# A graph network on one core: 4 KB of descriptor memory per partition in place of 16 KB

## The chip, the core and the metric

The kernel runs on one core of a Trainium2 chip. Five engines work side by side, each with its own list of instructions: PE (TensorE, matrix products), DVE (VectorE), ACT (ScalarE), POOL (GpSimd) and SP (SyncE, which here only issues transfers). They hand work to each other over semaphores. SBUF is the on-chip memory of 128 partitions, PSUM holds PE's sums, and DRAM is reached by DMA transfers, which any of SP, ACT and POOL can issue.

The metric is device time in microseconds, the median of several runs; less is better.

## What is computed

Four graph layers on 3125 nodes of 128 features with 50,000 edges, each followed by a residual sum and a normalization. The edges are sorted by their target node (`dst`).

```python
x = _layernorm(x + _L0_gnn_ref(...))   # edge MLP, mean over each node's edges, node MLP
x = _layernorm(x + _L1_gnn_ref(...))   # two attention layers: softmax over each node's edges
x = _layernorm(x + _L2_gnn_ref(...))   # three layers of h @ Ws + mean(h[edge_src]) @ Wn + b
x = _layernorm(x + _L3_gnn_ref(...))   # softmax per feature over each node's edges, then one product
```

All of them need, for each edge, the row of its source node: `x[row]`, `h[src]`, `h[edge_src]`, `node_feats[src]`. These reads by index are the gathers that this document is about.

## The kernel before

The node features are kept as 26 tiles of 128 nodes. There are seven passes over the edges, in this order: mlp, gat1, gat2, sage0, sage1, sage2, pool. Ahead of each pass the rows that it needs are written to a table in DRAM (`table_mlp`, `table_gat1` and so on; the profile calls both attention tables `table_gat` and the three of sage `table_sage`). Then POOL fetches rows of that table by index.

One gather is one `indirect_dma_start` of POOL: 128 edges' rows, one row for each partition, with the indices in a column of `src_idx` or `src_block`. A row is 128 to 256 floats wide, by pass: 256 in mlp and sage1, 132 and 129 in gat1 and gat2, 128 in the others. A gather in mlp or sage takes a block of 128 consecutive edges, 391 blocks in all; in gat1, gat2 and pool it takes a step of a grid in which no step crosses from one tile of nodes to the next, 416 steps in all. That makes 391 + 416 + 416 + 3 x 391 + 416 = 2812 gathers.

Steps are handled in groups of four (`G`). The gathered rows land in rings in SBUF: 12 or 13 groups for mlp and sage (`RING_GROUPS`, filled by `gather_blocks`, line 532), 96 steps for the attention passes (`GAT_RING`, `gather_steps`, line 545), two groups for pool (`gather_pass`, line 518). POOL's instructions are the gathers and nothing else after a few constants; it waits for a table to be written, and, once a ring has been filled, for a group to be read before it overwrites it. Everything else follows behind: ACT makes one-hot matrices (line 1060), PE multiplies them with the gathered rows to sum them by target node (line 869 and 874 in sage, 664 to 673 in mlp, 775 in the attention passes, 801 reads the rows in pool), DVE adds and scans (line 1292 among others).

## Time and profile before

| | |
|---|---|
| median of 3 runs | 4355.46 us (4354.88 to 4362.7) |
| profiled execution | 4357.39 us, of which the span from first to last instruction is 4355.6 |
| POOL busy | 2741.0 us (63%), 2818 instructions |
| PE busy | 2469.4 us (57%), weight loads beside it 2035.8 |
| DVE busy | 2123.7 us (49%) |
| ACT busy | 2097.5 us (48%) |
| moved by DMA | 360.55 MB, mean 83 GB/s |

The busy share of an engine is a mean over stages that have different limits. The chain that ended last says which engine's work, or which wait, set the end: it is followed back from the last instruction, at each step to what released it. "issue" in it is time in which an engine waited for nothing that the profile shows. A row of a line gives its instructions' number, their busy time and the mean of one, or the shortest, median and longest; PEclk is the share of TensorE's full clock that was granted.

### The profile page before, as it was taken

The page shows a single profiled execution, that of the slowest core. Times are in us where ns is not written, and L with a number is a line of the kernel's source. Part 1 is how long each engine was busy: PE and PEld are TensorE (multiplying, and loading weights), DVE is VectorE, ACT ScalarE, POOL GpSimd, SP SyncE. Part 2 cuts the span into 40 slices and gives each one's busy share as a digit, 9 for nine tenths or more (in the row PEclk, how much of TensorE's full clock was granted, in tenths as well). Part 3 has the DMA queues.
Part 4 walks back from the last instruction along what each step waited for, and adds up shares of the span by engine and source line. Part 5 has one row for each costly group of instructions (what it writes and reads, how often), then busy time and mean ns, then how long its engine had stood idle before and what let it go on. Part 6 is the DMA issues. An engine that isn't in the chain of part 4 may idle for free.

```text
span 4355.6 us, 53110 instructions
## 1 busy us (share of the span) xinstructions
PE 2469.4 (57%) x12670; PEld 2035.8 (47%) x12670; DVE 2123.7 (49%) x5069; ACT 2097.5 (48%) x4649; POOL 2741.0 (63%) x2818
## 2 busy tenths in 40 slices
PE   6777774445443444534444755557444437777774
PEld 4666643344432444423333655555333336555553
DVE  5888854456563555540000222221000049999998
ACT  2888853244342334343343544332434417777773
POOL 4777704777717777537777377771777746666661
PEclk9999996555565555555555877788555559999997
DMA  5555503334313334212222233331222223333331
GB/s 180 152 160 161 159 17 72 77 84 84 80 35 83 79 79 81 56 42 53 53 53 52 79 106 105 106 105 28 53 53 53 53 61 100 97 96 97 96 97 34
DMA packets 303591, 360.55 MB, mean 83 GB/s; under 512 B 71579, under 2 KB 244560, under 8 KB 303024
## 3 DMA queue, kind: packets, MB, share of 16 engines
q0 software_dynamic: 102496, 236.78, 21.7%
q1 hardware_dynamic: 198198, 116.08, 10.4%
q10 hardware_dynamic: 2684, 5.18, 0.4%
q8 instruction: 94, 1.54, 0.1%
q14 instruction: 119, 0.97, 0.1%
HBM read 340.45 MB, written 17.32 MB: 82 GB/s over the span
## 4 chain that ended last, share of the span: by engine, by line
POOL 39%; issue 22%; DVE 20%; PE 12%; DMA 3%; DVEq 3%; ACT 1%; ACTq 0%; SPq 0%
POOL big L532 26%; POOL big L545 13%; DVE big L1292 5%; PE ps L664 4%; DVE w_run L1595 2%; DVE h_sb L1320 2%; PE ps L588 2%; PE ps L602 1%; DVE ps L1312 1%; DMA big<-table_gat,src_idx 1%; DVE big L1615 1%; PE ps L775 1%; PE ps L869 1%; PE ps L800 1%; DVEq L1292 1%
## 5 line engine op out<-in xcount | busy, mean ns | idle before, releaser
L532 POOL DMA_INDIRECT big<-table_sage,src_block x1173 | 1107.5, 944 | 592.7 <-issue 353.8
L545 POOL DMA_INDIRECT big<-table_gat,src_idx x832 | 785.6, 944 | 491.0 <-issue 246.0
L1292 DVE TENSOR_TENSOR big<-big,ps 128x257 f32 (+3 forms) x1664 | 586.4, 352 | 171.5 <-issue 21.4
L518 POOL DMA_INDIRECT rows<-table_pool,src_idx x416 | 476.3, 1145 | 266.8 <-PE ps L801 120.0
L532 POOL DMA_INDIRECT big<-table_mlp,src_block x391 | 370.7, 948 | 172.4 <-issue 116.1
L1060 ACT ACTIVATE rows<-iota,dst_rel 128x128 f32<-128x128 f32 x768 | 243.6, 387 | 262.3 <-PE ps L869 174.5
L869 PE MATMUL ps<-big,rows 128*128 x864 | 197.4, 401 | 255.7 <-DMA big<-table_sage,src_block 254.0
L1292 DVE TENSOR_TENSOR y_sb<-y_sb,ps 128x128 f32 x416 | 119.6, 287 | 419.4 <-PE ps L874 374.6
L869 PEld LDWEIGHTS ps<-big,rows 128*128 128x128 f32 x864 | 170.5, 294 | 282.2 <-issue 282.1
L664 PE MATMUL ps<-w_sb,ea_sb 128*128 128x256 f32 x832 | 211.2, 398 | 124.7 <-DVE h_sb L1320 111.6
L1075 ACT ACTIVATE chain<-chain 4x4 f32<-4x4 f32 (+1 forms) x24 | 7.1, 295 | 531.6 <-DVE y_sb L1506 531.6
L824 PE MATMUL ps<-y_sb,onehot 128*128 128x256 f32 x832 | 225.4, 394 | 61.1 <-DVE big L1292 58.8
L800 PE MATMUL ps<-ea_sb,ident 128*128 128x128 f32 x832 | 172.2, 289 | 148.6 <-DVE y_sb L1583 103.3
L1757 DVE TENSOR_SCALAR big<-ps,w_sb 128x416 f32<-128x416 f32 x16 | 10.4, 651 | 474.5 <-PE ps L886 474.5
L664 PEld LDWEIGHTS ps<-w_sb,ea_sb 128*128 128x128 f32 x832 | 152.6, 193 | 182.7 <-DVE h_sb L1320 152.6
L1784 DVE TENSOR_TENSOR y_sb<-ps,r_sb 128x512 f32<-128x512 f32 (+1 forms) x7 | 4.6, 653 | 476.3 <-PE ps L894 476.3
L775 PE MATMUL ps<-y_sb,rows 128*128 128x136 f32 (+1 forms) x672 | 167.2, 425 | 91.5 <-DVE y_sb L1540 91.3
L735 PE MATMUL ps<-ident,y_sb 128*128 128x128 f32 (+1 forms) x26 | 11.3, 435 | 348.2 <-DVE y_sb L1467 348.2
L800 PEld LDWEIGHTS ps<-ea_sb,ident 128*128 128x128 f32 x832 | 127.7, 194 | 171.6 <-issue 102.6
L673 PE MATMUL ps<-h_sb,onehot 128*128 128x257 f32 x832 | 199.9, 383 | 3.5 <-DVE big L1292 3.5
L824 PEld LDWEIGHTS ps<-y_sb,onehot 128*128 128x128 f32 x832 | 142.5, 191 | 113.5 <-DVE big L1292 98.3
L775 PEld LDWEIGHTS ps<-y_sb,rows 128*128 128x128 f32 x672 | 143.0, 310 | 104.9 <-DVE y_sb L1540 104.6
(300 smaller groups left out, 6487.3 us busy)
## 6 DMA issues: line engine op xcount, KB each, us to landing
ea_sb<-in_ea_blocks SPq DMA_DIRECT2D x832, 64.0 KB
ea_sb<-rel_rows SPq DMA_DIRECT2D x208, 128.0 KB
big<-table_sage,src_block POOLq DMA_INDIRECT x1173, 2.6
big<-table_gat,src_idx POOLq DMA_INDIRECT x832
big<-neg_rows SPq DMA_DIRECT2D x104, 128.0 KB, 3.3
rows<-table_pool,src_idx POOLq DMA_INDIRECT x416
big<-table_mlp,src_block POOLq DMA_INDIRECT x391
w_sb<-in_wpack ACTq DMA_DIRECT2D x1, 2374.0 KB, 13.1
```

Source lines behind the costliest of these rows:

```text
L518: pool.indirect_dma_start(to[g % 2][:, j, 0:ROW[k]], None, table[k], bass.IndirectOffsetOnAxis(src_idx[:, step:step + 1], 0)).then_inc(loa ...
L532: pool.indirect_dma_start(ring[:, (block + RING_FIRST[k]) % (n * G), :], None, table[k], bass.IndirectOffsetOnAxis(src_block[:, block:bloc ...
L545: pool.indirect_dma_start(ring[:, step % GAT_RING, :], None, table[k], bass.IndirectOffsetOnAxis(src_idx[:, step:step + 1], 0))\
L588: mm = pe.matmul(to, act[:, pick(t)], w, start=(n == 0), stop=(n == len(terms) - 1 and bias is None))
L664: mm = pe.matmul(pre(g % 2)[:, j, :], ea_sb[:, g % 2, j, :], weight("W1a", 1), start=True, stop=True)
L673: mm = pe.matmul(ps[:, 4 + j, 0:SUMS["mlp"]], onehot[:, g % 2, j, :], elus[:, g % 2, j, :], start=True, stop=True)
L775: mm = pe.matmul(sums_bank(g, j, width), onehot_of(k, g)[:, j, :], weighted[:, g % 2, j, 0:width], start=True, stop=True)
L800: pe.matmul(to, ident[:, :], ea_sb[:, b, j, :], start=True, stop=False)
L824: mm = pe.matmul(ps[:, 6 + j // 2, (j % 2) * 256:(j % 2) * 256 + width], onehot[:, b, j, :], turned[:, b, j, 0:width], start=True, stop=True)
L869: mm = pe.matmul(to, onehot_of(k, g)[:, j, :], row(j, 0), start=False, stop=False, skip_group_check=True)
L1060: ins = act.activation(onehot_of(k, g)[:, j, :], iota[:, 0:P], ACT.Square, bias=dst_rel[:, g * G + j:g * G + j + 1], scale=-1.0)
L1292: dve.tensor_tensor(to, to, bank_of(j), ALU.add).then_inc(accumulated, 1)
```

## The change

One argument is added to the call that makes the program object. It sets the memory for the descriptors of POOL's gathers to 4096 bytes per partition; without it 16,384 are set aside.

```diff
-    nc = _bacc.Bacc("TRN2", target_bir_lowering=False, num_devices=1)
+    nc = _bacc.Bacc("TRN2", target_bir_lowering=False, num_devices=1, dynamic_dma_scratch_size=4096)
```

No other line differs.

## Rows read from the trace of the kernel before

**Rows 1.** The page's chain that ended last, by engine and by line.

```profile
POOL 39%; issue 22%; DVE 20%; PE 12%; DMA 3%; DVEq 3%; ACT 1%; ACTq 0%; SPq 0%
POOL big L532 26%; POOL big L545 13%; DVE big L1292 5%; PE ps L664 4%; DVE w_run L1595 2%; DVE h_sb L1320 2%; PE ps L588 2%; PE ps L602 1%; DVE ps L1312 1%; DMA big<-table_gat,src_idx 1%; DVE big L1615 1%; PE ps L775 1%; PE ps L869 1%; PE ps L800 1%; DVEq L1292 1%
```

**Rows 2.** Busy time by stage: gat1, sage0, sage2, pool.

```profile
core 0: us, PE busy (x) PEld busy (x) DVE busy (x) ACT busy (x) POOL busy (x), PEclk, DMA share, GB/s
...
699.00:1283.00 584.00, 265.92 (x1480) 234.37 (x1481) 325.24 (x1073) 208.02 (x547) 392.81 (x416) 0.56 0.35 74
...
1896.00:2405.00 509.00, 242.97 (x904) 192.87 (x904) 18.81 (x34) 209.72 (x527) 368.89 (x391) 0.53 0.21 54
...
3035.00:3561.00 526.00, 224.76 (x941) 197.32 (x939) 28.48 (x65) 205.71 (x515) 367.86 (x390) 0.54 0.19 49
3561.00:4281.00 720.00, 529.11 (x3293) 414.83 (x3294) 707.32 (x1139) 524.49 (x1032) 476.33 (x416) 0.98 0.38 97
```

**Rows 3.** Waits of POOL: line, releaser, us in total, times, longest us.

```profile
POOL big L532 <- issue: 469.9, 1542, 0.3
POOL big L545 <- issue: 246.0, 807, 0.3
...
POOL rows L518 <- PE ps L801: 120.0, 97, 1.3
```

**Rows 4.** Line 532: shortest, median, longest in ns; then issue to landing.

```profile
L532 POOL DMA_INDIRECT big<-table_sage,src_block x1173: 938/944/961, 1904.7 to 3520.5; - x196
L532 POOL DMA_INDIRECT big<-table_mlp,src_block x391: 940/946/1326, 41.0 to 543.5; - x196
...
DMA to landing us min/median/max: 2.4/2.6/3.7
```

**Rows 5.** Line 545, the same view.

```profile
L545 POOL DMA_INDIRECT big<-table_gat,src_idx x832: 938/944/1074, 699.5 to 1820.2; - x167
```

**Rows 6.** The chain in sage1: start us, us, what.

```profile
2647.10 0.95 POOL big L532
2648.35 2.69 DMA big<-table_sage,src_block
2651.21 1.61 PE ps L869 x8
2652.81 1.72 PE ps L874 x8
2654.59 0.94 POOL big L532
```

**Rows 7.** The page's costliest groups: busy us, mean ns, idle before.

```profile
L532 POOL DMA_INDIRECT big<-table_sage,src_block x1173 | 1107.5, 944 | 592.7 <-issue 353.8
L545 POOL DMA_INDIRECT big<-table_gat,src_idx x832 | 785.6, 944 | 491.0 <-issue 246.0
...
L532 POOL DMA_INDIRECT big<-table_mlp,src_block x391 | 370.7, 948 | 172.4 <-issue 116.1
```

**Rows 8.** POOL in order of time, mlp pass: start us, us, idle before it.

```profile
40.98 1.10 POOL L532 DMA_INDIRECT big<-table_mlp,src_block  x1 [39.60 <-DVE src_idx L1239]
42.39 0.95 POOL L532 DMA_INDIRECT big<-table_mlp,src_block  x1 [0.30 <-issue]
43.64 0.95 POOL L532 DMA_INDIRECT big<-table_mlp,src_block  x1 [0.30 <-issue]
...
67.40 1.11 POOL L532 DMA_INDIRECT big<-table_mlp,src_block  x1 [0.30 <-issue]
68.82 1.11 POOL L532 DMA_INDIRECT big<-table_mlp,src_block  x1 [0.30 <-issue]
70.23 1.33 POOL L532 DMA_INDIRECT big<-table_mlp,src_block  x1 [0.30 <-issue]
71.86 1.10 POOL L532 DMA_INDIRECT big<-table_mlp,src_block  x1 [0.30 <-issue]
```

## The prediction

> **What bounds the kernel now.** I read four views, in this order. First the chain that ended last, by engine and by line [rows 1]: POOL has 39% of the span and "issue" 22%, and the lines behind them are the two that issue gathers, L532 and L545. So three fifths of the time is POOL issuing one gather after another. Then the stages [rows 2]: in gat1, sage0 and sage2 no engine but POOL is busy for more than two thirds of the stage, and the 391 gathers of sage0 take 368.9 us of POOL. In the pool stage the picture turns: DVE is busy 707.32 of 720 us.
>
> Third, what POOL itself waits for [rows 3]. Between two gathers of L532 there are 469.9 us of "issue" in 1542 pieces, 305 ns each, and none is longer than 0.3 us; L545 has 246.0 us in 807 pieces, again 305 ns and none longer. Nothing in these passes has POOL waiting for a place to put a descriptor. Fourth, one gather [rows 4, 5]: 944 ns in the middle, 938 to 961 over all 1173 of the sage passes. With 305 ns in between, a gather starts every 1.249 us. It lands 2.6 us after its issue, 3.7 at the latest [rows 4]. So two gathers are on their way at a time, three at the worst (3.7 / 1.249 = 2.96).
>
> How the pace reaches the end: in sage1 the chain goes from gather to gather, then over a landing of 2.69 us to the matmuls at L869 and L874, and so on [rows 6]. A gather that takes 1 ns longer therefore costs 1 ns each time it is on the path, and up to 1173 + 832 + 391 = 2396 of them are (I count the mlp pass in full, which is on the safe side). The 416 of the pool stage are not: POOL waits there 97 times, 120.0 us, for PE to read a buffer [rows 3], so each of them could take 0.29 us more (120.0 / 416) before anything is late, and behind that stands DVE.
>
> **The change part by part.** It edits no instruction: no gather, wait, DMA or queue is added, removed or moved. Three things can follow from it.
>
> *The memory is gone round more often.* The trace shows that it is gone round already. 2812 gathers of 128 rows are 359,936 rows; 16 KB in each of 128 partitions are at most 2,097,152 bytes, or 5.8 per row, which can't hold where a row comes from and where it goes. So places have been used again and again in this run, and with a quarter of the memory that happens four times as often. What does one such turn cost? In the waits between gathers nothing [rows 3]. In the gathers themselves I bound it by all that is above the ordinary: busy time less count times median [rows 4, 5, 7]. mlp: 370.7 - 391 x 0.946 = 0.8 us; gat: 785.6 - 832 x 0.944 = 0.2; sage: 1107.5 - 1173 x 0.944 = 0.2. That is 1.2 us for the whole kernel, were every unusual gather a turn. Four times as many turns then add at most 3 x 1.2 = 3.6 us. The other end is nothing, and that is what I take, for most of the excess has a place of its own: four gathers of 1.10 to 1.33 us in a row at 67.40 to 71.86 us [rows 8], which is no regular turn, while the sage passes, with three times as many gathers as mlp, show 0.2.
>
> *POOL might wait for a place.* It does if what is issued and not yet landed no longer fits. At most three gathers are under way [rows 4], so the memory has to hold four. In 4 KB of each of 128 partitions, 512 KB, four gathers of 128 rows may use 1024 bytes a row, as much as the widest row itself; if only 16 partitions carry it, 128 bytes a row, and if only one does, 8. So it is enough unless nearly all partitions are left out. Cost: 0. The price if I am wrong is under the rivals.
>
> The Trainium skill gives a size for this: "DMA: Bandwidth & Descriptors" (Terms, The descriptor swizzle, SWDGE vs HWDGE vs iDMA) has 16-byte descriptors, rings of 16 partitions for each direction, and nine descriptors per DMA engine for a transfer to 128 partitions. By that, as an estimate, 4 KB hold 28 gathers and 16 KB hold 113, and the sum is 0 as well.
>
> *Fewer descriptors are kept.* If POOL looked through what it has written before each gather, a smaller memory would make it faster. The start of the kernel tests this, since nothing has been written yet: the second and third gather take 0.95 us with 0.30 before them [rows 8], the medians later 944 and 946 [rows 4, 5]. No gain from an empty memory, so none from a smaller one: 0, with the 2 ns between the passes' medians as the uncertainty, 2396 x 2 ns = 4.8 us to the good side.
>
> *The layout.* If the tiles of SBUF lie behind this memory, all of them move 12 KB down. The gathers of the sage passes write in turn into 52 places, up to 53 KB apart in a partition, and stay within 938 to 961 ns and 2.4 to 3.7 us to land [rows 4]; the place does not matter to them. For the other engines I take nothing too: in the paced passes they wait for gathers, and in the pool stage, where DVE has 13 us to spare in 720 [rows 2], a loss would show in full, so there is no cover, only no reason for a loss.
>
> Sum: 0, with ends -4.8 and +3.6 us. The profiled execution took 4357.39 us, its span 4355.6 and 1.8 around it; that run is 1.9 above the median of the three runs, 4355.46, and I forecast for the median: 4355.5 us.
>
> **The rivals.**
>
> *POOL waits for landings (slower).* Place: the gather that finds no room, at L532 and L545. Point: room for fewer than three gathers at once. With room for two, a gather starts every (2.6 + 0.305) / 2 = 1.45 us in place of 1.249, so 0.2 us x 2396 = 0.49 ms more: 4840 us. With room for one it is every 2.9 us: 1.65 x 2396 = 3.95 ms, 8310 us. For it: nothing in the trace says where the memory lies. Against it: the 8 to 1024 bytes a row above. The Trainium skill, "Debugging Trainium Hangs" (4. Descriptor Overflow), warns that too many descriptors for this memory on the Pool queue make a kernel hang, which speaks against a smaller one; by its worst case there would be no time at all, and no row of this trace can show it. A chance of 0.04, and 0.02 more that a turn costs what the 16 KB never showed, over 8.7 us in all.
>
> *Shorter bookkeeping (faster).* If each gather became as quick as the quickest seen, 938 ns, 6 ns x 2396 = 14.4 us would go: 4341 us. Against it stands the start of the kernel [rows 8]. Chance 0.04.
>
> *The change does nothing.* If the size is settled elsewhere, or the memory is far larger than what is under way, the time is the same, 4355.5, and the trace too. This can't be told from my forecast by the time; 0.05 of what I give to no change.
>
> **How the numbers follow.** Forecast with the last rival: 0.90. A difference of under 0.2%, 8.7 us, is about what a measurement of this kernel can't tell from no change: one of the three runs is 7 us above the other two. Both ends of the sum lie within that. The range: below, 4355.5 - 4.8 = 4350.7, so 4350; above, 4355.5 + 3.6 = 4359.1, and since one run of three already gave 4362.7, 4363. Faster by over 0.2%: 0.04, the rival of shorter bookkeeping; slower: 0.06, the waiting and the dearer turn.
>
> **What would show it right or wrong.** Right: the sage gathers again at 944 ns in the middle with nothing over some 970, the "issue" time before them again 305 ns with none longer than 0.3 us, landings of 2.4 to 3.7 us. A dearer turn would show as long gathers, or long gaps, at even distances. Waiting for room would show in the first pass, from the gather on that no longer fits, as a pitch of 1.45 us or more. Shorter bookkeeping would show as a median under 940 in every pass. I would be wrong if the passes' pitch moves by more than 3.6 ns, since 8.7 us / 2396 is all it takes.

## The result, and the profile after

The kernel with 4 KB takes 4414.71 us (median of 6 runs, 4410.9 to 4416.64) against 4357.49 us for the kernel before in the same series (6 runs, 4354.88 to 4362.7): 1.013 times as long, with a 95% interval of 1.0117 to 1.0143. That is 57 us more. I had forecast no change, 4350 to 4363 us. The profiled execution took 4417.44 us, its span 4415.6, 60.0 more than the span before.

Where it went is seen at once when the passes are compared by line. The costliest groups of the page after (busy us, mean ns of one, idle before it), which answer to [rows 7]:

```profile
L532 POOL DMA_INDIRECT big<-table_sage,src_block x1173 | 1107.8, 944 | 594.3 <-issue 353.8
L545 POOL DMA_INDIRECT big<-table_gat,src_idx x832 | 786.0, 945 | 548.1 <-issue 301.8
...
L532 POOL DMA_INDIRECT big<-table_mlp,src_block x391 | 370.4, 947 | 173.3 <-issue 116.7
```

On the mean the gathers took as long as before. The two lines of `gather_blocks` have the same idle time within 2 us. The idle time before L545 went from 491.0 to 548.1 us, and that 57.1 us is all of what the medians differ by. The waits of POOL after (us in total, times, longest us), beside [rows 3]:

```profile
POOL big L532 <- issue: 470.4, 1544, 0.3
POOL big L545 <- issue: 301.8, 806, 3.1
...
POOL rows L518 <- PE ps L801: 130.1, 98, 1.8
```

In the attention passes a gap of up to 3.1 us appears where none was over 0.3, and the profile names nothing that POOL waited for. The same lines by source (shortest, median, longest ns; first and last start), beside [rows 4, 5], and who waited for L545 (us in total, times; before the change it was 363.6 us, 26 times):

```profile
L532 POOL DMA_INDIRECT big<-table_sage,src_block x1173: 940/944/962, 1963.6 to 3580.4; - x196
L532 POOL DMA_INDIRECT big<-table_mlp,src_block x391: 942/946/1325, 40.7 to 544.2; - x196
...
L545 POOL DMA_INDIRECT big<-table_gat,src_idx x832: 938/944/1223, 701.4 to 1878.3; - x167
...
  DVE y_sb L1466: 419.1, 26
```

From first to last gather the attention passes took 1120.7 us before [rows 5] and 1176.9 now, 56.2 more; the mlp pass 502.5 and 503.5, the three sage passes 1615.8 and 1616.8 [rows 4]. Now POOL in order of time (start us, us, idle before it), at the start of gat1 and of gat2:

```profile
733.97 0.94 POOL L545 DMA_INDIRECT big<-table_gat,src_idx  x1 [0.30 <-issue]
735.22 0.94 POOL L545 DMA_INDIRECT big<-table_gat,src_idx  x1 [0.31 <-issue]
738.60 0.94 POOL L545 DMA_INDIRECT big<-table_gat,src_idx  x1 [2.44 <-issue]
...
777.40 0.94 POOL L545 DMA_INDIRECT big<-table_gat,src_idx  x1 [0.30 <-issue]
780.77 0.94 POOL L545 DMA_INDIRECT big<-table_gat,src_idx  x1 [2.43 <-issue]
...
1359.91 0.94 POOL L545 DMA_INDIRECT big<-table_gat,src_idx  x1 [0.30 <-issue]
1363.37 0.94 POOL L545 DMA_INDIRECT big<-table_gat,src_idx  x1 [2.51 <-issue]
```

There are 26 such gaps, 13 in each attention pass. The count of gathers between them is the clue; line 545 again, cut to the time from the start of gat1 to the first gap, from there to the second, and from the start of gat2 to its first:

```profile
L545 POOL DMA_INDIRECT big<-table_gat,src_idx x28: 940/944/1020, 701.4 to 735.2; - x28
...
L545 POOL DMA_INDIRECT big<-table_gat,src_idx x32: 940/944/1035, 738.6 to 777.4; - x32
...
L545 POOL DMA_INDIRECT big<-table_gat,src_idx x24: 940/944/961, 1331.2 to 1359.9; - x24
```

28 gathers, then a gap every 32; in gat2 the first comes after 24. So the memory holds 28 gathers, which agrees with the estimate in the prediction from the Trainium skill ("DMA: Bandwidth & Descriptors", Terms, The descriptor swizzle, SWDGE vs HWDGE vs iDMA). And 32 is a number of the kernel: at line 548 a batch of 32 gathers in a row raises one semaphore, `batch_gathered[g // BATCH % 3]`. In mlp and sage a semaphore is raised by 4 gathers in a row, and again only 48 or 52 gathers later. The 24 fit as well: the last batch of gat1 and the first of gat2 raise the same semaphore, and four gathers of the former were issued after its gap.

The gap reaches the end as the prediction's pace does. The chain of waits after, in gat2:

```profile
1449.42 0.94 POOL big L545
1450.37 2.38 issue
1452.75 0.94 POOL big L545
...
1456.49 2.58 DMA big<-table_gat,src_idx
```

A gather lands about 2.55 us after its start. In a gap the next start comes 3.38 us after the last one's start (735.22 to 738.60), 2.13 us more than the usual 1.249. 26 x 2.13 = 55.4 us, nearly all of the loss: POOL waits each time until the gather that it has just issued has landed. The semaphore updates in the trace say so too: in all 26 gaps the next start is 0.83 us behind the landing of that gather, whether it landed 2.49 or 3.21 us after its own start (the latter is the gap of 3.1 us).

### The profile page after: what moved, and what is told of

The parts are those of the page before. It is cut to its first block, busy times and chain, and to the rows that moved or that the text cites. A ratio compares the mean times of both kernels' runs of the same rounds, so it can differ in the third digit from the quotient of the medians.

```text
span 4415.6 us, 53110 instructions
## 1 busy us (share of the span) xinstructions
PE 2473.3 (56%) x12670; PEld 2038.3 (46%) x12670; DVE 2123.2 (48%) x5069; ACT 2098.2 (48%) x4649; POOL 2733.6 (62%) x2818
## 4 chain that ended last, share of the span: by engine, by line
POOL 39%; issue 22%; DVE 20%; PE 12%; DMA 3%; DVEq 3%; ACT 1%; ACTq 0%; SPq 0%
POOL big L532 25%; POOL big L545 13%; DVE big L1292 5%; PE ps L664 4%; DVE w_run L1595 2%; DVE h_sb L1320 2%; PE ps L588 1%; PE ps L602 1%; DVE ps L1312 1%; DMA big<-table_gat,src_idx 1%; DVE big L1615 1%; PE ps L775 1%; PE ps L869 1%; DMA big<-table_sage,src_block 1%; PE ps L800 1%
## 5 line engine op out<-in xcount | busy, mean ns | idle before, releaser
L532 POOL DMA_INDIRECT big<-table_sage,src_block x1173 | 1107.8, 944 | 594.3 <-issue 353.8
L545 POOL DMA_INDIRECT big<-table_gat,src_idx x832 | 786.0, 945 | 548.1 <-issue 301.8
L532 POOL DMA_INDIRECT big<-table_mlp,src_block x391 | 370.4, 947 | 173.3 <-issue 116.7
```

The lines of the kernel that those rows point to most:

```text
L532: pool.indirect_dma_start(ring[:, (block + RING_FIRST[k]) % (n * G), :], None, table[k], bass.IndirectOffsetOnAxis(src_block[:, block:bloc ...
L545: pool.indirect_dma_start(ring[:, step % GAT_RING, :], None, table[k], bass.IndirectOffsetOnAxis(src_idx[:, step:step + 1], 0))\
```

## The experiments

The question was what must have landed before POOL may use a place again. Not the gather that had the place: it was issued 28 gathers, 35 us, ago. All kernels are the changed one with the edit shown; times stand against runs of the kernel before on the same chip, 4357.47 us for the first four and 4356.15 for the last four. Where semaphores are split, DVE at line 1464 waits for all of them with the counts that belong to them.

**Two semaphores by turns.**

```diff
-                            .then_inc(batch_gathered[g // BATCH % 3], 16)
+                            .then_inc(batch_gathered[g // BATCH % 3][step % 2], 16)
```

> 4 KB as in the changed kernel, but the gathers of the attention passes raise two semaphores by turns (even and odd steps) in place of one for 32 gathers in a row; DVE waits for both. Theory A (places are given back in runs of gathers that raise the same semaphore, a run when the last of it issued so far has landed): a run is now one gather, so no gap of 2.4 us at L545, 246 us of issue time there as before the change, 4357 us, no change against the kernel before. Theory B (a place is given back when everything issued so far on its semaphore has landed): the place asked for lies on a semaphore that was raised one or two gathers ago, so POOL still waits, in about 76 gaps of 0.9 us by my count over the gathers: some 67 us, 4425 us. Theory C (each time round the memory costs a fixed price in these passes, whatever the semaphores): 4415 us, gaps as in the changed kernel.

4376.47 us, 1.0045 times the kernel before (1.0032 to 1.0059). None of the three gave it. POOL in this run, at the first gap:

```profile
729.89 0.94 POOL L545 DMA_INDIRECT big<-table_gat,src_idx  x1 [0.31 <-issue]
731.14 0.94 POOL L545 DMA_INDIRECT big<-table_gat,src_idx  x1 [0.30 <-issue]
733.26 0.94 POOL L545 DMA_INDIRECT big<-table_gat,src_idx  x1 [1.18 <-issue]
```

The gaps are still 26, the first again after 28 gathers, but each is shorter: the idle time before L545 is 512.9 us, 21.9 over the kernel before, or 0.84 a gap. From the start at 729.89 to the one at 733.26 there are 3.37 us, the 3.38 of the changed kernel, only counted from the gather before the last. So POOL now waits for that one. Theory A falls, as single gathers would have been given back long ago, and C, as the semaphores decide. B has the right kind of wait but three times too many of them.

**One semaphore for 16 in a row.**

```diff
-                            .then_inc(batch_gathered[g // BATCH % 3], 16)
+                            .then_inc(batch_gathered[g // BATCH % 3][g % BATCH // (BATCH // 2)], 16)
```

> 4 KB, one semaphore for 16 gathers in a row of the attention passes in place of 32. Theory A: a run of 16 fits into the 28 places, and when its places are asked for its last gather was issued 12 gathers or 15 us ago: no gap, 4357 us. Theory B: the same here, since a semaphore is not raised again for 80 gathers: 4357 us. Theory C: 4415 us.

4356.9 us, 1.0 (0.9991 to 1.0009). POOL's waits at L545:

```profile
POOL big L545 <- issue: 246.6, 809, 0.3
```

With 4 KB and all tiles where the changed kernel has them, the whole loss is gone. It lies in how the semaphores are shared, not in the place of the tiles nor in the number of turns.

**5 KB and 3 KB**, the semaphores as they were.

```diff
-    nc = _bacc.Bacc("TRN2", target_bir_lowering=False, num_devices=1, dynamic_dma_scratch_size=4096)
+    nc = _bacc.Bacc("TRN2", target_bir_lowering=False, num_devices=1, dynamic_dma_scratch_size=5120)
```

> The changed kernel with 5 KB in place of 4 KB: by the gaps of the changed kernel (28 gathers in 4 KB) room for 35 gathers. Theory A: a run of 32 fits, and its places are asked for when three more gathers have been issued, 3.7 us after its last: no gap but perhaps one between the two attention passes, where two runs join; 4357 to 4360 us. Theory C: the price goes with the number of turns, 4/5 of 57 us: about 4403 us. A rival that blames the new place of the tiles in SBUF (11 KB lower in place of 12): 4415 us.

4362.31 us, 1.0009 (1.0 to 1.0018). One gap is left, in gat2 after its third gather, where 32 gathers of gat1's last batch and 3 of gat2's first make the 35 that fit, all on one semaphore:

```profile
1301.34 0.95 POOL L545 DMA_INDIRECT big<-table_gat,src_idx  x1 [0.30 <-issue]
1302.59 0.94 POOL L545 DMA_INDIRECT big<-table_gat,src_idx  x1 [0.30 <-issue]
1306.45 0.94 POOL L545 DMA_INDIRECT big<-table_gat,src_idx  x1 [2.92 <-issue]
```

It costs 2.6 us over the usual; the other 2 us of the 4.8 are within the interval. Theory C wanted 4403 us.

> The changed kernel with 3 KB: room for 21 gathers. Theory A: one gap in each run of 32 as with 4 KB, only earlier, at the 21st gather of a batch first: 27 gaps of 2.1 us over the usual pitch, 57.5 us, 4415 us, the same as with 4 KB. Theory C: 4/3 of 57 us, 76 us, 4434 us.

4434.33 us, 1.0175 (1.016 to 1.0191). The number is that of theory C, by luck: the trace shows another cause. There are 27 gaps, where C has to have 35 (26 x 4/3), and they stand where room for 21 puts them, the first after 21 gathers. But each is dearer: idle before L545 is 566.8 us, 75.8 over the kernel before, 2.8 a gap. POOL and SP around the first, in order of time:

```profile
722.10 0.94 POOL L545 DMA_INDIRECT big<-table_gat,src_idx  x1 [0.30 <-issue]
...
723.35 1.04 POOL L545 DMA_INDIRECT big<-table_gat,src_idx  x1 [0.30 <-issue]
...
723.61 0.32 SPq L444 DMA_DIRECT2D ea_sb<-rel_rows  x1
...
727.42 0.94 POOL L545 DMA_INDIRECT big<-table_gat,src_idx  x1 [3.03 <-issue]
```

The load of `rel_rows`, 128 KB, is issued 0.26 us after the gather that POOL will wait for, and that gather lands later: the next start is 4.07 us after it in place of 3.38. Of the 27 gaps, 22 have such a load issued between 0.7 us before the awaited gather and 0.9 us after it, and these cost 2.3 to 3.4 us over the usual pitch; the five without cost 2.0 to 2.1. With 4 KB none of the 26 gaps has a load there, though one of them costs 2.8 us all the same. That the load is the cause is read from these places; no run was made without the loads. So my size for this run was off while the places held.

**What exactly is given back.** I made two theories out of the first run: D looks at the oldest gather's semaphore; E keeps one mark for each semaphore, and takes the one that lies furthest back.

```diff
-                            .then_inc(batch_gathered[g // BATCH % 3], 16)
+                            .then_inc(batch_gathered[g // BATCH % 3][step % STEPS % 3], 16)
```

> 4 KB, three semaphores by turns in the attention passes. With two by turns POOL still waited 26 times, but for the gather before the last: 0.84 us a time in place of 2.1. Theory D (POOL looks at the oldest gather kept and waits for all that was issued on its semaphore): the 28th gather of a batch finds step 0, whose semaphore was last raised by step 27, the gather just issued: 26 gaps of 2.1 us over the usual, 54 us, 4411 us. Theory E (POOL keeps for each semaphore only where its newest gather ends; when the memory is full it takes the semaphore whose newest gather lies furthest back, waits for that and gives back everything up to it): that is step 25, three gathers or 3.75 us back, and it takes 2.53 us to land and 0.83 from there to the next start: no gap, 4357 us.

4358.19 us, 1.0005 (0.9996 to 1.0015), no gap at L545. That is theory E's forecast, and D falls. One, two and three semaphores by turns cost 2.13, 0.84 and 0 us a batch: each further semaphore moves the awaited gather back by one pitch of 1.25 us.

```diff
-                            .then_inc(batch_gathered[g // BATCH % 3], 16)
+                            .then_inc(batch_gathered[g // BATCH % 3][int(0 < step % STEPS < 24)], 16)
```

> 4 KB, two semaphores in the attention passes: one for step 0 and steps 24 to 31 of a batch, the other for steps 1 to 23. When the 28 places are taken, the oldest gather is step 0, whose semaphore was raised a moment ago by step 27; the other semaphore was last raised by step 23, 5 us ago. Theory D: POOL waits for step 27, about 25 gaps of 2.1 us, 53 us, 4410 us. Theory E: it gives back everything up to step 23 without a wait, no gap, 4357 us.

4355.85 us, 1.0001 (0.9992 to 1.001). POOL's waits at L545 in this run:

```profile
POOL big L545 <- issue: 245.6, 806, 0.3
```

No gap, though the oldest gather's semaphore had been raised by the gather just issued. D falls a second time. With E the other passes can be read too (below).

**4864 bytes and 2 KB**, one semaphore for 32 again.

> The changed kernel with 4864 bytes: room for 33 gathers, so a batch of 32 fits, and its places are asked for by the second gather of the next batch, 2.5 us after the last one of the batch. Theory E (and D): 24 gaps of 0.86 us over the usual pitch (2.53 to land and 0.83 to the start, less 2.5), at the 33rd gather and every 32 from there, 21 us, 4379 us. A price that goes with the number of turns: 57 x 4096 / 4864 = 48 us, 4405 us.

4379.65 us, 1.0055 (1.0041 to 1.0068), 24 gaps. The first:

```profile
737.01 0.94 POOL L545 DMA_INDIRECT big<-table_gat,src_idx  x1 [0.30 <-issue]
738.26 0.94 POOL L545 DMA_INDIRECT big<-table_gat,src_idx  x1 [0.30 <-issue]
740.38 1.01 POOL L545 DMA_INDIRECT big<-table_gat,src_idx  x1 [1.18 <-issue]
```

It comes after 33 gathers, and 740.38 less 737.01 is 3.37 us again: the awaited gather is the 32nd, the last of its batch. The other gaps cost 0.8 to 1.3 us, but for the one where the two attention passes join: all 33 places there are on one semaphore, POOL waits for the gather just issued, and the gap costs 2.9 us.

> The changed kernel with 2 KB: room for 14 gathers. Theory E: two gaps in a batch of 32, 52 in all, first at the 14th and the 28th gather, none in the other passes. At 2.1 us over the usual pitch that is 110 us, 4467 us; where a load of 128 KB for the same pass falls into the wait, as with 3 KB (2.9 us over the usual there), up to 150 us, 4507 us. Expected 4480.

4463.02 us, 1.0246 (1.0231 to 1.0262), 52 gaps, the first two:

```profile
718.54 0.94 POOL L545 DMA_INDIRECT big<-table_gat,src_idx  x1 [3.12 <-issue]
...
737.91 0.94 POOL L545 DMA_INDIRECT big<-table_gat,src_idx  x1 [2.20 <-issue]
```

14 gathers stand before each of the two. Idle before L545 is 593.8 us, 102.8 over the kernel before, 2.0 a gap. The loads that made 3 KB dear fall into three of them (the first is one), and an ordinary gap costs 1.9 us where I had put 2.1, so this came out below even the lower of my two sums, 4467 us.

The room in each size is that of 4 KB scaled: 28 gathers become 35, 33, 21 and 14 with 5120, 4864, 3072 and 2048 bytes.

## Why the prediction was wrong

**The step that failed** is "POOL might wait for a place": "It does if what is issued and not yet landed no longer fits. At most three gathers are under way [rows 4], so the memory has to hold four." I took it that a place comes free when its own gather has landed. The runs show another rule. POOL gives places back by semaphore: it takes the semaphore whose newest gather lies furthest back, waits until that one has landed, and gives back all places up to it. A gather that raises a semaphore again thus holds on to the places of all earlier ones on it. Where 32 gathers in a row raise one semaphore and 28 fit, the newest of them is the gather just issued. Gather by gather, the rule has POOL wait at the same gathers of the attention passes that show a gap, in all nine kernels with a smaller memory, four of them with other semaphores, and at no others; that POOL's program works this way inside is inferred from them.

**The rival "POOL waits for landings"** had the mechanism, and the wrong point: "room for fewer than three gathers at once". The point is the number of gathers in a row on one semaphore and those issued while the last of them lands: 35 lose nothing but one gap, 33 lose 0.87 us a batch (3.37 less two pitches of 1.249), 28 lose 2.13. 34 would leave three pitches, 3.75 us, and should do by the same sum; they were not run. So its price, a wait at each gather of 2396, was far too high; I gave it a chance of 0.04. It also named L532, where nothing happened: there, four gathers share a semaphore.

**The sentence "nothing in these passes has POOL waiting for a place"** was true of lines 532 and 545 and drew the wrong line around the question. The full memory did show in the trace of before, in the pass that I had set aside because DVE bounds it. In the kernel before, POOL's waits there, its line 518 up to the first odd gap, and the gathers behind that gap and two more:

```profile
POOL rows L518 <- issue: 99.1, 318, 1.8
```

```profile
L518 POOL DMA_INDIRECT rows<-table_pool,src_idx x113: 938/947/1879, 3569.1 to 3750.2; - x113
```

```profile
3753.52 0.94 POOL L518 DMA_INDIRECT rows<-table_pool,src_idx  x1 [1.79 <-issue]
...
3942.41 0.94 POOL L518 DMA_INDIRECT rows<-table_pool,src_idx  x1 [0.76 <-issue]
...
4132.20 0.94 POOL L518 DMA_INDIRECT rows<-table_pool,src_idx  x1 [0.58 <-issue]
```

After 113 gathers of the pass there is an odd gap of 1.79 us without a releaser, in the middle of a group. Two more follow, after 225 and 337 gathers, 112 further on each time, where "issue" is 0.3 us at every other gather. The rule puts them there: of the 113 gathers the last is on one of the pass's two semaphores, and the newest on the other is the one before it, so 112 places come back at a time. 113 is the estimate that the prediction has for 16 KB, and a quarter of it is 28. This gap, set beside the 32 of line 548, would have been the reason to ask who shares a semaphore.

**What held.** "The memory is gone round more often" at no cost: the sage gathers stay at 940 to 962 ns with issue gaps of 0.3 us, though with 28 places, by the rule, the memory is now full in every pass; the bound of 3.6 us was not needed. "Fewer descriptors are kept" brought nothing, medians 944 and 946 as before. "The layout" cost nothing: with two semaphores of 16 gathers in a row, or three by turns, the time is that of the kernel before while every tile lies where the change puts it. The pool stage hid what came to it: 694.5 us from first to last gather before, 694.6 after (3629.0 to 4323.6).

**The sign to look for** was named ("a pitch of 1.45 us or more, from the gather on that no longer fits"), but for the first pass and each gather. It came in the second pass, once in 32. The sign of the dearer turn, "long gaps, at even distances", is what the trace shows, but a turn as such costs nothing: the kernels with 16 in a row and with three by turns go round 4 KB just as often. The warning from the Trainium skill, "Debugging Trainium Hangs" (4. Descriptor Overflow), did not come true down to 2 KB: the kernels slowed, none hung.

## What to carry to other kernels

Before the descriptor memory of a queue is made smaller, count how many gathers in a row raise the same semaphore, not how many are under way: with n of them the memory should hold n and as many more as are issued while one lands. Here, with n = 32, room for 35 was enough but for one gap where two batches on one semaphore meet, and 33 was not. Where the memory can't hold them, splitting the semaphore into 16 in a row costs one more wait for the reader and gave back the whole 57 us; two by turns gave back only part. A pass that another engine bounds is still worth reading for gaps without a releaser, since a limit may show there alone.

## What the runs showed of the hardware that was not expected

The gap after the awaited landing grows with what is given back. By the semaphore updates in the traces, the next gather starts 0.66 us after the landing with 2 KB (14 gathers), 0.75 with 3 KB (21), 0.83 with 4 KB (28) and 0.91 in the one gap with 5 KB (35), 0.012 us for each.

In the pool stage with 4 KB, two semaphores take turns every four gathers. By the rule, the first time the memory is full, 24 of 28 places are given back, and from there it is full every 24 gathers. POOL in the changed kernel, at the second such place:

```profile
3701.55 1.57 POOL L518 DMA_INDIRECT rows<-table_pool,src_idx  x1 [1.21 <-PE ps L801]
...
3706.18 0.94 POOL L518 DMA_INDIRECT rows<-table_pool,src_idx  x1 [0.31 <-issue]
3708.92 0.98 POOL L518 DMA_INDIRECT rows<-table_pool,src_idx  x1 [1.79 <-PE ps L801]
```

Idle time and gather are 1.21 + 1.57 = 2.78 us at an ordinary group and 1.79 + 0.98 = 2.77 here: the idle time is about 0.6 us longer, and the gather behind it shorter by as much. Between two gathers of the attention passes nothing shows at all: in the kernel with one semaphore for steps 1 to 23 and the other for the rest, 24 places come back there 25 times by the rule, and no gap is over 0.3 us. The first gap in the pool stage of before was dearer: 1.79 + 0.94 us, where an ordinary second gather of a group has 0.30 + 1.20 (3623.14 in that pass), so 1.2 us more; the two later ones, 0.76 + 0.94 and 0.58 + 0.94, cost 0.2 us more and nothing. Why the price differs so with the same 112 places stays open; none of it is on the path.
